# Other places for the waits of GpSimd's gathers, and another order and width of the loads of ids, in a DLRM tower

### What does this kernel compute?

```python
e = stack([tbl_f[ids[:, f]] for f in range(26)], axis=1)     # 512 x 26 x 128
all_emb = concatenate([bottom_output[:, None, :], e], axis=1)
gram = einsum('bfd,bgd->bfg', all_emb, all_emb)
z = gram[:, triu_i, triu_j]                                  # 512 x 351
h = concatenate([z, bottom_output], axis=1)
h = maximum(h @ W_top1 + b_top1, 0.0)                        # 479 -> 512
h = maximum(h @ W_top2 + b_top2, 0.0)                        # 512 -> 256
y = h @ W_top3
```

### What was edited?

Before, gather number 5 + 3n (counted from 0 over all tiles) waits for lookup n, and gathers 45, 48, 51 and 57 wait for half grams 1, 3, 4 and 5. After, gather 4 + 3n waits for lookup n, and ten gathers from number 42 to 58 wait for a half gram, for a half of the first layer (`l1`), or for the second layer (`l2`). The gathers' ids go first on SyncE's queue; the ids of the first lookup go on ScalarE's queue. The ids of lookups 2 to 10 are broadcast to 125 partitions instead of 128.

```diff
-PACE_HOT = {5 + 3 * n: n for n in range(1, NO + 1)}
-PACE_GRAM = {45: 1, 48: 3, 51: 4, 57: 5}
+PACE = {4 + 3 * n: ("hot", n) for n in range(1, NO + 1)}
+PACE.update({42: ("gram", 1), 43: ("gram", 2), 45: ("gram", 3), 47: ("gram", 4), 49: ("l1", 1), 51: ("l1", 2),
+             53: ("l2", 1), 54: ("gram", 5), 56: ("l1", 3), 58: ("l1", 4)})
@@ load_table(i), SyncE
-                sp.dma_start(ids_bc[:, a, 0, :], ids_t[i:i + 1, :].to_broadcast([P, B])).then_inc(idbc_in[a], 16)
+
+                n = P if i < 2 else OP
+                if i > 0:
+                    sp.dma_start(ids_bc[0:n, a, 0, :], ids_t[i:i + 1, :].to_broadcast([n, B])).then_inc(idbc_in[a], 16)
@@ SyncE, ahead of load_table(0)
+            sp.dma_start(ids_sb[:], ids.rearrange("(p t) f -> p t f", p=P)).then_inc(ids_in, 16)
             load_table(0)
@@ GpSimd, ahead of each gather
-                        if t * NG + s in PACE_HOT:
-                            pool.wait_ge(hot_done, PACE_HOT[t * NG + s])
-                        if t * NG + s in PACE_GRAM:
-                            pool.wait_ge(gram_done, PACE_GRAM[t * NG + s])
+                        if t * NG + s in PACE:
+                            stage, n_done = PACE[t * NG + s]
+                            pool.wait_ge({"hot": hot_done, "gram": gram_done, "l1": l1_done, "l2": l2_done}[stage],
+                                         n_done)
@@ ScalarE, its first instruction
-            act.dma_start(ids_sb[:], ids.rearrange("(p t) f -> p t f", p=P)).then_inc(ids_in, 16)
+            act.dma_start(ids_bc[:, 0, 0, :], ids_t[0:1, :].to_broadcast([P, B])).then_inc(idbc_in[0], 16)
```

### Where does the old version spend its time?

The page is one execution under the profiler, slowest core; times in us unless marked ns, Lnnn a source line. Parts: engine busy times, 40 slices in busy tenths (PEclk is TensorE's granted clock), DMA queues, the critical chain, the costliest instruction groups (busy, mean ns, idle before and its releaser), DMA issues.

```text
span 125.1 us, 2514 instructions
## 1 busy us (share of the span) xinstructions
PE 104.3 (83%) x980; PEld 85.6 (68%) x980; DVE 73.1 (58%) x161; ACT 61.5 (49%) x146; POOL 62.4 (50%) x69
## 2 busy tenths in 40 slices
PE   6999994997599999999723396969299998999892
PEld 2368882875478887887512296859298997899780
DVE  2399997831999699999100064959106163339321
ACT  4373487062967499605500053945127365339241
POOL 4398778873878478765787262647716300000000
PEclk9999999999959999999985559999999999999999
DMA  2995999746548889930121101011110100000000
GB/s 60 288 413 142 276 253 357 234 153 150 189 97 286 263 180 385 329 103 25 42 63 42 42 26 45 25 43 42 52 37 21 42 5 0 0 8 0 5 0 1
DMA packets 6494, 14.78 MB, mean 118 GB/s; under 512 B 1681, under 2 KB 2193, under 8 KB 6482
## 3 DMA queue, kind: packets, MB, share of 16 engines
q1 hardware_dynamic: 4418, 10.62, 27.3%
q0 software_dynamic: 1920, 3.94, 10.1%
q10 hardware_dynamic: 144, 0.05, 0.3%
HBM read 14.61 MB, written 0.00 MB: 117 GB/s over the span
## 4 chain that ended last, share of the span: by engine, by line
PE 62%; issue 13%; DMA 7%; POOL 7%; DVE 5%; ACT 3%; DVEq 0%
PE gram_ps L562 15%; PE gram_ps L525 7%; PE gram_ps L530 7%; POOL emb L385 7%; PE mlp_ps L591 7%; PE mlp_ps L530 6%; PE mlp_ps L525 6%; DMA emb<-in_tbl_dram,ids_sb 4%; PE turn_ps L543 4%; DVE z_sb L268 3%; PE mlp_ps L631 3%; DMA ids_sb<-in_ids_dram 3%; PE mlp_ps L567 2%; PE mlp_ps L639 2%; ACT z_sb L268 2%
## 5 line engine op out<-in xcount | busy, mean ns | idle before, releaser
L385 POOL DMA_INDIRECT emb<-in_tbl_dram,ids_sb x60 | 61.0, 1016 | 35.1 <-issue 15.8
L485 DVE TENSOR_SCALAR hot<-ids_bc,row_f 125x1024 fp32r<-125x1024 int32 x43 | 30.2, 762 | 5.4 <-PE mlp_ps L530 2.9
L268 DVE COPY z_sb<-gram_ps 32x128 f32<-32x128 f32 (+1 forms) x64 | 17.0, 266 | 24.3 <-remote 14.7
L562 PE MATMUL gram_ps<-embT 128*64 128x56 f32 x512 | 21.3, 237 | 10.0 <-issue 9.6
L562 PEld LDWEIGHTS gram_ps<-embT 128*64 128x64 f32 x512 | 19.1, 150 | 12.3 <-issue 11.4
L268 ACT COPY z_sb<-gram_ps 32x128 f32<-32x128 f32 (+1 forms) x64 | 15.7, 245 | 22.0 <-remote 13.6
L525 PE MATMUL gram_ps<-hot,upper_sb 125*128 125x512 f32 x64 | 16.6, 402 | 0.0
L255 ACT COPY embT<-turn_ps 128x512 f32<-128x512 f32 (+2 forms) x18 | 10.5, 601 | 11.4 <-remote 6.8
L530 PE MATMUL gram_ps<-hot,lower_sb 125*128 125x512 f32 x64 | 15.9, 390 | 0.0
L490 DVE TENSOR_TENSOR lower_sb<-tbl_sb,upper_sb 125x1024 fp32r<-125x1024 f32 (+2 forms) x13 | 13.7, 1067 | 1.8 <-issue 1.8
L414 ACT CAST upper_sb<-tbl_sb 125x512 fp32r<-125x512 f32 (+1 forms) x22 | 13.0, 642 | 2.7 <-PE gram_ps L530 1.9
(11 more groups left out here) (50 smaller groups left out, 76.8 us busy)
## 6 DMA issues: line engine op xcount, KB each, us to landing
tbl_sb<-in_hot_tables_dram SPq DMA_DIRECT2D x9, 512.0 KB
ids_bc<-in_ids_t_dram SPq DMA_DIRECT2D x11, 256.0 KB
emb<-in_tbl_dram,ids_sb POOLq DMA_INDIRECT x60, 2.5
w1p_sb<-in_w_pairs_dram SPq DMA_DIRECT2D x1, 768.0 KB
tbl_sb<-in_hot_tables_dram SPq DMA_DIRECT2D x1, 640.0 KB
tbl_sb<-in_hot_tables_dram SPq DMA_DIRECT2D x2, 256.0 KB
w_sb<-in_W_top_dram SPq DMA_DIRECT2D x1, 512.0 KB
bot_sb<-in_bottom_t_dram SPq DMA_DIRECT2D x1, 256.0 KB
```

Source lines behind the costliest of these rows:

```text
L268: last = copy(dst.rearrange("p w b (k q) -> p w b k q", k=2), own)
L385: pool.indirect_dma_start(emb[:, t % 2, s, :], None, tbls[f], bass.IndirectOffsetOnAxis(ids_sb[:, t, f:f + 1], 0))\
L485: nc.vector.tensor_scalar(hot[0:OP, b, r:r + 2, :], ids_bc[0:OP, a, :, :], rows[0:OP, r:r + 1], None, ALU.is_equal).then_inc(hot_ready, 2)
L562: last = nc.tensor.matmul(out, own.rearrange("p j s -> p (j s)"), windows, start=True, stop=True)
```

### What were the times without the change?

| | before |
|---|---|
| median of the runs | 128.23 us (128.18 to 129.12) |
| the profiled execution | 126.91 us, span 125.1 us |
| granted TensorE clock, mean | 0.945 |
| TensorE matmul busy | 104.3 us, 83% of the span |
| VectorE busy | 73.1 us, 58% |
| ScalarE busy | 61.5 us, 49% |
| GpSimd busy | 62.4 us, 50% |
| share of TensorE in the chain that ended last | 62% |
| "issue" in that chain | 13% |
| mean DMA rate | 118 GB/s |

### Faster or slower?

| | before | after | ratio, 95% interval |
|---|---|---|---|
| first measurement, median | 128.07 us | 126.07 us | 0.98 (0.9723 to 0.9877) |
| second measurement, median | 127.32 us | 124.28 us | 0.9691 (0.9612 to 0.977) |
| the profiled execution | 126.91 us, span 125.1 | first 127.51 us, span 125.7; second 124.89 us, span 123.1 | |

The change makes the kernel faster by 2 to 3%, a third to a half of the 6 us that were forecast.

A forecast was written before the change was run, and what follows sets the result against it. TensorE was taken to bound the kernel, in lookups, then grams. Savings of about 4 us (first half gram), 1 (smaller gaps), 0.5 (clock) and 0.5 (start) made about 6 us from 128.23: 122.3 us, between 119.0 and 126.6.

The forecast's parts named there:

- gathers starve the first half gram: First half gram: GpSimd's gathers starve TensorE of something while it runs many small matmuls; some 9.5 us lost to gaps.
- The half rate of the matmuls behind the gathers: After the gathers stop: matmuls without gaps but at half rate, 72 in 4.16 us against 64 in 2.01 us.
- the first half gram would give about 4 us: First half gram: with gathers stopped after number 41, it ends near 67 us and saves about 4 us.
- 1 by smaller gaps: Next half grams: later gathers in ones and twos cause smaller gaps; some 2.3 us should fall by about 1 us.
- 0.5 by the clock: If the clock falls for a shorter time, up to 2 us more come back; 0.5 us counted.
- the later gathers come free of charge: Later half grams: no moved gather becomes late, each landing several us before its transposes; no cost was counted.
- moving the ids to the head of SyncE's queue is worth 0.5 us: At the start: gathers may begin somewhat sooner, the sixth lookup's wait for ids_bc takes most back; 0.5 us counted.
- the loads to 125 partitions count nothing: Loads of ids for the lookups: 125 partitions could be a little slower or faster; nothing counted.
- The forecast's way to slower: Lookups and half grams: badly spread ids_bc loads hold lookups while gathers stall every half gram; about 130 us, slower 0.06.

### Why the forecast named the right mechanism and two to three times the gain

**The main cause.** GpSimd's gathers stall TensorE in the half grams, with gaps of about 1 us where they follow one another. The change takes three gathers away from the first half gram, which shortens from 11.74 to 7.92 us, and puts others beside half grams 5 and 6, which had run clean in 2.05 us each and now take 2.94 and 4.72 us. The net is 2.0 us between the profiled spans (125.1 and 123.1 us) and 2 to 3% in the medians (126.07 us against 128.07, and 124.28 against 127.32).

**That gathers starve the first half gram: right.** With all gathers kept away from it, the half gram took 2.12 us to ScalarE's first copy, and the gaps moved behind it to where the gathers then ran. The half rate of the matmuls behind the gathers, which the forecast took into the same reading, was the clock: before the change the granted clock stood at 0.50, its lower level of 1.2 GHz, from 65.0 to 75.0 us, after TensorE had been busy for only 1.24 of the 3.63 us from 61.37 us on.

**That the first half gram would give about 4 us: right.** It gave 3.82 us (11.74 - 7.92). The rest of that stage was to give 1.5 us, 1 by smaller gaps and 0.5 by the clock, and gave 0.93 (23.61 - 18.86 = 4.75 us in all). The gaps behind the first half gram fell by 1.26 us in the chain (from 2.32 to 1.06), so it was the clock that gave nothing back. The stretch at 0.50 did become shorter, from 10.0 to about 6.5 us, but what went was time in which TensorE mostly stood in gaps; behind the first half gram it worked at the low clock for 5.0 us instead of 3.5. The granted clock of the stage rose only from 0.78 to 0.82 of full speed.

**That the later gathers come free of charge: wrong, and this is the step that failed.** The forecast asked whether a gather could come too late for its transposes, and counted gathers in ones and twos as a gain alone. In the second profile after none came too late: from the first half gram on, TensorE waited for no gather. It did not price what the same gathers do to the half grams that they now stand beside, though it had just priced that effect for the first half gram. Before the change GpSimd issued no gather beside half grams 5 and 6; the next one waited until half gram 5 had ended, and the last had been issued at 97.16 us, ahead of half gram 6 at 98.98. After it, gathers 57 to 59 run from 93.75 us to 98.15 us, beside half gram 6 from 94.30 us on. The stretch from half gram 6 to layer 3 grew from 5.39 to 8.05 us, all on the path, since ScalarE's copies and layer 3 follow the half gram. Half gram 5 lost 0.89 us, of which the stretch from the first layer to layer 2 gave back 0.70 (from 6.74 to 6.04 us). Counted by stages, 0.17 and 2.66 us, this is 2.83 us given back: 4.75 us gained, 0.10 by an earlier start and 2.83 lost leave the 2.0 us. With the last four gathers moved behind half gram 6 and all else as in the change, the stretch fell to 5.40 us and the kernel took 122.42 us against 124.28: that shows the cause of the largest part. The 0.89 us of half gram 5, beside which one gather now ran, were not tested apart.

**That moving the ids to the head of SyncE's queue is worth 0.5 us: not seen.** The first gather started at 4.67 us against 4.80, TensorE's wait for gathers rose from 1.8 to 2.6 us, and the first half gram started at 59.89 us against 59.99. The kernel with the new waits alone took 0.9812 of the time before, the changed one with the ids to 128 partitions again 0.9834, with overlapping intervals.

**That the loads to 125 partitions count nothing: no price shows in the medians, but the loads themselves became slow, a term that the forecast set at nothing without a reason.** ScalarE's wait for ids rose from 3.0 us to 13.2 and 15.0 us. The narrow loads left 1,582 packets under 512 B instead of 1,681, that is 99 fewer for nine loads, 11 for each load. The Trainium skill, "DMA: Bandwidth & Descriptors", section "Why a DMA increments its semaphore by 16 and not by 1", says that a DMA issued on SyncE's queue runs on the largest number of engines up to 16 that divides the slowest dimension of both its sides, and that each of these engines posts a semaphore write of its own. By that rule 125 partitions take 5 engines instead of 16, and 11 writes fall away; the packets of this case agree. What it costs varied: the last lookup ended at 59.22, 60.19, 60.35 and 63.30 us in the four profiles with loads to 125 partitions, and between 58.88 and 59.31 us in the four with 128. The changed kernel took 0.98 and 0.9691 of the time before, with the ids to 128 partitions again 0.9834, so a price in the median is not shown.

**The forecast's way to slower** combined slow ids with gathers that stall every half gram alike. Both of its parts were seen in some measure, but in the second profile the ids' delay hid behind the lookups, which ended at 59.22 us against 59.31, and half grams 5 and 6 lost less (0.89 and 2.67 us) than the first gained.

**What stays open.** What a gather takes from TensorE is not settled; no run separated the issuing on GpSimd from the moving of the rows. One gap points at the moving: in half gram 6 after the change TensorE stood from 95.31 to 95.69 us, while GpSimd issued nothing and the DMA engines were 0.75 busy. But before the change TensorE worked without a gap from 60.0 to 60.5 us while the DMA engines moved 115 GB/s. The size of the narrow loads' cost is open as well.

### What carries over to other kernels?

When a transfer is moved away from a stage that it stalls, look up what stands at its new place, and price it there with the figure measured at the old one; "it arrives in time" is only half the question. Here eight gathers beside the first half gram had cost it 9.6 us (11.74 us beside them, 2.12 us without), 1.2 us each, and three beside half gram 6 then cost it 2.67 us, 0.9 each; the old figure would have been a fair estimate. Meanwhile the larger matmuls of the first layer showed no gap: groups of six took 0.67 us with and without gathers. A broadcast trimmed from 128 to 125 partitions moves 2% fewer bytes and can still land later: ScalarE's wait for the ids was 3.0 to 4.2 us in the four profiles with 128 partitions and 8.3 to 15.0 us in the four with 125.

### What did the runs show of the hardware that was not expected?

- A gather need not stall TensorE at once. With gather 36 starting at 61.97 us, the first gap came at 63.22 us, and after the change the first 45 matmuls of the first half gram ran without a gap although gathers 36 and 37 had started at 58.94 and 60.19 us.
- Beside a gather, the signal of a half gram's end can also come late. In half gram 5 after the change the records have the 64 matmuls busy for 2.23 us from 86.75 us, but ScalarE's first copy starts only at 89.76 us; before, without a gather beside it, they were busy for 2.08 us from 92.30 us, and the copy started at 94.42 us. That the gather is the cause is not shown by itself.
- With nine loads of ids of 250 KB to 125 partitions ScalarE waited 13.2 us for ids; with nine of 256 KB to 128 partitions, and all else as in the change, it waited 4.2 us.
